# Graph attention over 8192 nodes: every fourth block in plain fp32, all x_lo on GpSimd, x work spread over eight blocks

## What was changed

Plain blocks are b = 3, 7, 11, ... instead of 7, 15, 23, ..., with three buffers `x_whole` instead of two. GpSimd makes every `x_lo`; before, VectorE made seven of sixteen. The steps of a batch's x work are put at fixed distances ahead of its first block: product 8 blocks, dots 7 and 5, scaling 4, `x_hi` and `x_lo` 2. VectorE's product no longer waits for GpSimd's `w_lo`, and comes between `w` of its block and the sums of the block before; GpSimd's `w_lo` of that block waits for it in every batch that VectorE multiplies.

```diff
-WHOLE = tuple(range(7, BLOCKS, 8))
+WHOLE = tuple(range(3, BLOCKS, 4))
-WHOLE_SLOTS = 2
+WHOLE_SLOTS = 3
+STEADY = range(FIRST_STEADY, BATCHES)
+X_DST_AT = {1: 2, 3: 3, **{first_block(m) - 8: m for m in STEADY}}
+DOTS_AT = {0: [(1, range(2))], 1: [(2, range(2))], 2: [(2, range(2, 4))], 4: [(3, range(4))]}
+for _m in STEADY:
+    DOTS_AT.setdefault(first_block(_m) - 7, []).append((_m, range(2)))
+    DOTS_AT.setdefault(first_block(_m) - 5, []).append((_m, range(2, 4)))
+SCALE_AT = {1: 1, 3: 2, 5: 3, **{first_block(m) - 4: m for m in STEADY}}
+X_HI_AT = {1: 1, 3: 2, 6: 3, **{first_block(m) - 2: m for m in STEADY}}
-VEC_LO = (3, 5, 7, 9, 11, 13, 15)
-ALONE_FROM = 3
...
 def pool_round(pool, r):
-            x_lo_part(pool, nc.gpsimd, x_lo_pool, r, 0)
+            pool_x_lo(pool, r, 0)
             for b in range(BLOCKS):
                 if b not in WHOLE:
                     pool.wait_ge(hi_ready, parts_made(r, b))
...
+                    if r == 0 and b in X_DST_AT:
+                        pool.wait_ge(x_dst_vec, VEC_DST.index(X_DST_AT[b]) + 1)
+                    if made_before(r, b, RING) > 0:
+                        pool.wait_ge(block_done, made_before(r, b, RING))
                     nc.gpsimd.tensor_tensor(w_lo[:, b % RING, :], w[:, b % RING, :],
                                             w_hi[:, b % RING, :].bitcast(F32), ALU.subtract).then_inc(lo_ready, 1)
-                m = starts(b + 1)
-                if m in POOL_LO:
-                    x_lo_part(pool, nc.gpsimd, x_lo_pool, r, m)
+                if b in X_HI_AT:
+                    pool_x_lo(pool, r, X_HI_AT[b])
...
 # ScalarE, after w_hi of block b
+                if b in SCALE_AT:
+                    act_scale_x(act, r, SCALE_AT[b])
+                if b in X_HI_AT:
+                    act_x_hi(act, r, X_HI_AT[b])
                 if r == 0:
-                    for m, part in dst_after(b):
+                    for m, part in DOTS_AT.get(b, ()):
                         act_dst(act, m, part)
...
 # VectorE, after w of block b
+                if r == 0 and b in X_DST_AT:
+                    x_dst_product(dve, nc.vector, x_dst_vec, X_DST_AT[b])
                 if b >= 1:
                     vec_sums(dve, r, b - 1)
-                m = x_dst_slot(b)
-                if r == 0 and m is not None:
-                    if m >= ALONE_FROM:
-                        dve.wait_ge(lo_ready, parts_made(0, b - 1))
-                    x_dst_product(dve, nc.vector, x_dst_vec, m)
-                m = x_lo_slot(b)
-                if m is not None:
-                    dve.wait_ge(lo_ready, parts_made(r, b - 1))
-                    x_lo_part(dve, nc.vector, x_lo_vec, r, m)
```

More of the change, by code:

```diff
@@ L56, with first_block @@
 BATCHES = len(BATCH_ENDS)
-WHOLE = tuple(range(7, BLOCKS, 8))
+WHOLE = tuple(range(3, BLOCKS, 4))
 PARTS = tuple(b for b in range(BLOCKS) if b not in WHOLE)
-WHOLE_SLOTS = 2
+WHOLE_SLOTS = 3
 assert all(b + 1 in BATCH_ENDS for b in WHOLE)
+FIRST_STEADY = 4
+def first_block(m):
+    return BATCH_ENDS[m - 1] if m else 0
+STEADY = range(FIRST_STEADY, BATCHES)
[6 more added lines that the diff above has]
+X_HI_AT = {1: 1, 3: 2, 6: 3, **{first_block(m) - 2: m for m in STEADY}}
 WARM_UPS = 3
@@ L65 @@
 POOL_DST = (1,)
-VEC_LO = (3, 5, 7, 9, 11, 13, 15)
-ALONE_FROM = 3
 VEC_DST = tuple(m for m in range(BATCHES) if m not in POOL_DST)
-POOL_LO = tuple(m for m in range(BATCHES) if m not in VEC_LO)
 TAIL = 1
@@ L165, in gat_kernel @@
         x_hi_ready = sem("x_hi_ready")
-        x_lo_pool = sem("x_lo_pool")
-        x_lo_vec = sem("x_lo_vec")
+        x_lo_ready = sem("x_lo_ready")
         w_ready = sem("w_ready")
@@ L252, in wait_x_lo @@
         def wait_x_lo(eng, r, m):
-            batches, made = (VEC_LO, x_lo_vec) if m in VEC_LO else (POOL_LO, x_lo_pool)
-            eng.wait_ge(made, r * len(batches) + batches.index(m) + 1)
+            eng.wait_ge(x_lo_ready, r * BATCHES + m + 1)
         def wait_x_place(eng, r, m):
@@ L268, in x_dst_product, with pool_x_lo @@
                               ALU.mult).then_inc(made, 1)
[L270 to L275, removed]
+        def pool_x_lo(pool, r, m):
+            pool.wait_ge(x_hi_ready, r * BATCHES + m + 1)
+            wait_x_place(pool, r, m)
+            nc.gpsimd.tensor_tensor(x_place(x_lo, m), work(m)[:, 0:parted(m), :], x_place(x_hi, m).bitcast(F32),
+                                    ALU.subtract).then_inc(x_lo_ready, 1)
         def parts_made(r, b):
@@ L296, in wait_x_whole_free @@
                 eng.wait_ge(block_done, n // len(WHOLE) * BLOCKS + WHOLE[n % len(WHOLE)] + 1)
-        def x_dst_slot(b):
-            return {0: 2, 2: 3}.get(b) if b < QUAD else starts(b + 7)
-        def x_lo_slot(b):
-            m = starts(b + 1)
-            return m if m in VEC_LO else None
         def wait_product_used(eng, r, t):
@@ L458, in act_x_hi @@
             nc.scalar.copy(x_place(x_hi, m), work(m)[:, 0:parted(m), :]).then_inc(x_hi_ready, 1)
[L460 to L466, removed]
         def act_round(act, r):
@@ L486, in act_round @@
                     nc.scalar.copy(w_hi[:, b % RING, :], w[:, b % RING, :]).then_inc(hi_ready, 1)
+                if b in SCALE_AT:
+                    act_scale_x(act, r, SCALE_AT[b])
+                if b in X_HI_AT:
+                    act_x_hi(act, r, X_HI_AT[b])
                 if r == 0:
-                    for m, part in dst_after(b):
+                    for m, part in DOTS_AT.get(b, ()):
                         act_dst(act, m, part)
-                m = starts(b + 1) if b < QUAD else starts(b + 3)
-                if m is not None:
[L493 to L496, removed]
             act.wait_ge(summed, (r + 1) * BLOCKS)
```

## What the kernel has to compute

```python
h = x @ W.T                       # x 8192 x 256, W 256 x 256
src, dst = h @ a1, h @ a2
e = leaky_relu(src[:, None] + dst[None, :], 0.2)
e = where(adj == 0, -9e15, e)     # adj 8192 x 8192 int32
out = layernorm(x + softmax(e, axis=1) @ h)
```

## The kernel as it stood

| what | value |
|---|---|
| time, median of 3 | 241.42 us |
| the profiled execution | 240.53 us, span 238.6 us |
| TensorE (PE) busy | 211.1 us, 88% |
| VectorE (DVE) busy | 195.4 us, 82% |
| GpSimd (POOL) busy | 153.6 us, 64% |
| ScalarE (ACT) busy | 142.0 us, 59% |
| DVE's `x_lo`, 7 of them | 1225 ns each |
| granted clock, by core | 0.971 to 0.992 |

### Its profile

The page is one execution under the profiler, slowest core; times in us unless marked ns, Lnnn a source line. Parts: engine busy times, 40 slices in busy tenths (PEclk is TensorE's granted clock), DMA queues, the critical chain, the costliest instruction groups (busy, mean ns, idle before and its releaser), DMA issues. The chain is left out here.

```text
span 238.6 us, 2757 instructions; the slowest of 8 cores (237.8 to 238.7 us)
## 1 busy us (share of the span) xinstructions
PE 211.1 (88%) x812; PEld 152.2 (64%) x812; DVE 195.4 (82%) x201; ACT 142.0 (59%) x318; POOL 153.6 (64%) x73
## 2 busy tenths in 40 slices
PE   5755988999989998999899989998999999999960
PEld 3523756667666766677667756775668667887750
DVE  0059796999699969996999799997999699995491
ACT  2074696488548764768467844785487549425360
POOL 0054787479755977499748973797379748991100
PEclk9998599999999999999999999999999999999985
DMA  4999999999986998667455735573567350000022
GB/s 78 283 359 332 319 351 313 317 335 320 330 259 165 361 222 281 174 172 227 109 168 172 225 120 168 183 189 113 166 176 240 93 176 0 3 0 0 0 88 96
DMA packets 14291, 45.83 MB, mean 192 GB/s; under 512 B 1856, under 2 KB 4416, under 8 KB 13376
## 3 DMA queue, kind: packets, MB, share of 16 engines
q1 hardware_dynamic: 14272, 45.62, 62.0%
HBM read 44.57 MB, written 1.05 MB: 191 GB/s over the span
## 5 line engine op out<-in xcount | busy, mean ns | idle before, releaser
L393 POOL TENSOR_TENSOR w_lo<-w,w_hi 128x1024 fp32r<-128x1024 f32 x56 | 133.5, 2404 | 49.5 <-issue 34.0
L486 ACT CAST w_hi<-w 128x1024 fp32r<-128x1024 f32 x55 | 57.8, 1050 | 66.7 <-DVE w L564 65.4
L598 DVE SCALAR_TENSOR_TENSOR sum_ps<-w,node_v,sum_ps 128x1024 f32<-128x1024 f32 x63 | 80.6, 1279 | 0.1
L564 DVE SCALAR_TENSOR_TENSOR w<-row_ps,node_q,adj_sb 128x1024 f32<-128x1024 f32 x63 | 80.5, 1278 | 0.0
L746 PE MATMUL acc<-w_lo,x_hi 128*128 128x512 f32 x224 | 63.6, 406 | 9.7 <-POOL w_lo L393 9.6
L746 PE MATMUL acc<-w_hi,x_hi 128*128 128x512 f32 x224 | 65.3, 413 | 4.8 <-ACT w_hi L486 2.2
L746 PE MATMUL acc<-w_hi,x_lo 128*128 128x512 f32 x224 | 60.8, 394 | 0.0
L746 PEld LDWEIGHTS acc<-w_lo,x_hi 128*128 128x128 f32 x224 | 40.8, 190 | 26.7 <-POOL w_lo L393 19.3
L746 PEld LDWEIGHTS acc<-w_hi,x_hi 128*128 128x128 f32 x224 | 42.1, 192 | 20.3 <-issue 8.8
L746 PEld LDWEIGHTS acc<-w_hi,x_lo 128*128 128x128 f32 x224 | 42.6, 190 | 9.3
L267 DVE TENSOR_TENSOR x_work<-x_sb,dst_vec 128x1024 f32<-128x1024 f32 (+1 forms) x16 | 21.2, 1324 | 19.4 <-POOL w_lo L393 14.3
(11 more groups left out here) (57 smaller groups left out, 78.3 us busy)
## 6 DMA issues: line engine op xcount, KB each, us to landing
adj_sb<-adj SPq DMA_DIRECT2D x64, 512.0 KB, 4.8
x_sb<-x SPq DMA_DIRECT2D x7, 1024.0 KB, 12.8
rows_t<-x_rows_t SPq DMA_DIRECT2D x2, 512.0 KB, 8.9
x_sb<-x SPq DMA_DIRECT2D x2, 512.0 KB, 9.6
res<-x_rows SPq DMA_DIRECT2D x1, 1024.0 KB, 23.0
out<-res SPq DMA_DIRECT2D x4, 256.0 KB, 2.2
w_nat<-W SPq DMA_DIRECT2D x1, 256.0 KB, 2.9
w_t<-W_t SPq DMA_DIRECT2D x1, 256.0 KB, 19.0
```

The source lines that it names most:

```text
L393: nc.gpsimd.tensor_tensor(w_lo[:, b % RING, :], w[:, b % RING, :], w_hi[:, b % RING, :].bitcast(F32), ALU.subtract).then_inc(lo_ready, 1)
L486: nc.scalar.copy(w_hi[:, b % RING, :], w[:, b % RING, :]).then_inc(hi_ready, 1)
L564: nc.vector.scalar_tensor_tensor(w[:, b % RING, :], row_ps[:, :], node_q[:, b:b + 1], adj_block(b).bitcast(U32), ALU.max, ALU.min).then_in ...
L598: made = nc.vector.scalar_tensor_tensor(sum_ps[:, :], w[:, b % RING, :], v, sum_ps[:, :], ALU.mult, ALU.add)
```

## Timing with the edit

The kernel now needs 5.1% less time.

The changed kernel takes 228.84 us (median of 4 runs, 228.21 to 230.46) against 241.35 us before: a ratio of 0.9487, 95% interval 0.9435 to 0.9539. It is 12.5 us faster; 234.4 us were forecast, with a range that ended at 231.5 us.

What follows compares the result with a forecast made beforehand. TensorE at 23.20 us per eight blocks was taken as the bound, the GpSimd and VectorE chain just under it. 241.4 - 7.7 (loop) + 0.7 (last eight blocks), start unchanged, gave 234.4 us, range 231.5 to 239.0.

Steps and rivals of the forecast that it cites:

- Bound and price: Steady loop: TensorE sets the pace, but not alone; its work in eight blocks rises 0.72 us to 23.20 us.
- gaps of 2.41 us in eight blocks: Steady loop before: TensorE needs 22.48 of 24.89 us and idles the rest, because of GpSimd and VectorE.
- the chain of those two engines: Four blocks after: three subtractions, one x_lo, the product, 10.4 us; with about 1.1 us of handovers 11.5 us.
- The prediction's opening words: Steady loop before the change: TensorE sets the pace, but not alone; eight blocks take 24.89 us.
- The last eight blocks: End of the kernel: they already run without gaps and get 0.7 us longer.
- 23.6 us taken for the loop: Six steady periods: eight blocks take 23.2 to 24.0 us instead of 24.89; 23.6 us taken, 7.7 us less in all.
- the start taken as unchanged: The start of the kernel: taken as unchanged, with no term in the sum.
- the product's new place: Loop: product behind x_lo, ahead of the next subtraction, plain block between; GpSimd should stand still, VectorE's wait shrinks.
- The slow side: Loop: ScalarE, in order, delays three casts in four blocks by 0.5 us each; chain 13 us, time 248 us; slower 0.07.

## Afterwards

### Why the prediction had the side right and the size wrong

**The main cause.** The kernel is faster because every second group of four blocks lost one of GpSimd's 2.40 us subtractions, which sat in a chain of GpSimd and VectorE that set the pace of the loop. (A block in parts needs ScalarE's cast `w_hi` and GpSimd's subtraction `w_lo` before TensorE can take it; a plain one needs neither.) From block 7 to block 55 the loop took 139.49 us instead of 149.46 us; the start, up to block 7, gave another 3.9 us. Making every fourth block plain, and nothing else, brought 242.07 us to 229.72 us; the whole change has 228.84 us. Shortening that subtraction in seven blocks, without one more plain block, brought 241.78 us to 229.85 us, and shortening ScalarE's cast in the same blocks left 242.22 us. The rest of the change, without the added plain blocks, was slower than the kernel before: 245.53 us.

**Bound and price: right.** The prediction said that TensorE had gaps of 2.41 us in eight blocks because of GpSimd and VectorE, that two plain blocks and six in parts need 23.20 us of TensorE, and that the chain of those two engines would come to about 11.5 us in four blocks. The trace after has 23.22 us in eight blocks and 11.48 us from product to product. The prediction's opening words, that TensorE sets the pace before the change though not alone, were loose: shortening GpSimd's subtraction, with TensorE's work untouched, took eight blocks from 24.89 to 23.05 us. The last eight blocks, forecast 0.7 us longer, are 0.6 us longer.

**Wrong: 23.6 us taken for the loop.** With the chain's 11.5 us just under TensorE's 11.60 us, the prediction took 23.6 us for eight blocks, 0.4 us above TensorE's 23.20 us, and gave no reason for the 0.4 us. They took 139.49 / 6 = 23.25 us, and TensorE was busy for all of the 139.49 us. Of the two chains of nearly the same length, TensorE's and that of the other two engines, the loop cost the longer one and almost nothing more: every 11.48 us a product against every 11.61 us a plain block, so the chain ran ahead and TensorE found its parts made. The rings of four blocks leave room for that; no kernel with shorter rings was run. Six periods of eight blocks lost 10.0 us instead of 7.7 us, so this step accounts for 2.3 of the 5.6 us by which the forecast was high.

**Wrong: the start taken as unchanged.** The prediction gave no reason for it. From the first matmul to block 7 the time fell from 29.09 to 25.23 us; as the set-up ran 0.7 us later in the execution shown, block 7 came 3.2 us earlier; that is most of the rest of the miss. Making every fourth block plain, and nothing else, brought the stretch to 26.34 us: TensorE's waits for GpSimd's pieces in it fell from 4.1 to 1.8 us, so the same chain holds TensorE up there too. All of the change without the added plain blocks brought it to 27.99 us (27.6 us on the other cores). The two parts, 2.75 and 1.1 us (1.5 us on the other cores), come to about the whole 3.86 us. A piece of the second part is the order of two instructions. Before, VectorE multiplied batch 2 by `dst_vec` ahead of making the weights of block 1. With that put back into the changed kernel, block 1 started 2.4 us later and the stretch took 27.11 us, because the product began just behind a subtraction of GpSimd and took 3.44 us with block 1's weights behind it. On the one core of that run on which it began ahead of the subtraction, it took 1.23 us, and the stretch took 24.56 us. The kernel before shows the same: 26.08 us on the one core where this product took 1.22 us, and 28.8 to 29.1 us on the other seven, where it took 2.0 to 3.4 us.

**Right, but not needed: the product's new place.** The prediction counted on VectorE's product coming behind x_lo, with a plain block between, where GpSimd stands still. That is what the trace shows, but the gain in the loop does not need it: with the x work at its old places and every fourth block plain, TensorE runs without a gap too (116.07 of 116.07 us), and with all x_lo moved to GpSimd as well the time is 230.22 us, the same within the intervals. The plain block between is what makes the new place work, as the prediction had it. With the new places kept and a block in parts there, GpSimd has already begun its next subtraction, and the product takes 3.33 us instead of 1.23 us; the loop went at 25.6 us in eight blocks. The Trainium skill (SBUF — State Buffer, section "SBUF: two separate sides") says that VectorE, with two inputs in SBUF, and GpSimd take turns at a shared port for whole instructions. The trace agrees: the product that began 0.15 us into a 2.40 us subtraction ended 1.1 us after that subtraction did.

**The slow side did not come.** The prediction's way to a slower kernel was that ScalarE, in order, holds up the casts. ScalarE was busy for 90.81 of 139.49 us, and no cast held TensorE up. GpSimd did wait for casts, 1.05 to 1.5 us at a time, but ahead of 37 of its casts in 145 us ScalarE stood waiting itself, for VectorE's `w`.

### What to carry to other kernels

An engine that is busy for three quarters of a loop can still set its pace if it passes work to a second engine and back. To find out, follow one period link by link: what fills each stop of the engine, and what that work had waited for. If the links close to a ring that is as long as the period, with hardly a gap in it, taking one piece out of that ring pays, even at a price on TensorE, until the next engine is full: here a plain block cost TensorE 0.72 us and took 2.40 us off the chain. Before counting several edits of one change together, ask which one shortens the chain; the others may give nothing in the loop, or cost time without it.

### What the runs showed of the hardware

A plain fp32 matmul of 512 columns took TensorE 0.43 us (3.44 us for eight), and an fp32r one 0.227 us (2.72 us for twelve), at the full granted clock. So a plain block costs only 1.26 times a block in three fp32r passes, and it needs no cast and no subtraction.

The same x_lo of 128 x 768 took VectorE 0.96 us, with the plain blocks alone, and GpSimd 1.85 us, after the whole change. The Trainium skill (GPSIMD Engine Reference, section "Elementwise — side-by-side cycle accounting") has GpSimd 1.96 times slower at an addition of two tensors. These traces agree, with 1.93 times for a subtraction. The slower engine cost no time that can be told here: 229.72 us with seven of the x_lo on VectorE, 230.22 us with all on GpSimd.

VectorE's product of 128 x 1,024, with both inputs in SBUF, took 1.23 us where GpSimd stood still and 3.3 to 3.4 us where it began within 0.15 us behind the start of a GpSimd subtraction. Its weights step, with one input in PSUM, took 1.27 to 1.28 us beside GpSimd's work too.
